# Attention stage of a fused transformer block: routing reordered, last key part evicted in two token ranges, first scores after 8 projection passes, x transposes after those of head 0

## The edit

The tails of the query and key products (the last 64 of 192 columns of each head) are regrouped in the weights so that two banks hold tails of the same partitions, and one eviction instruction takes the tails of two heads from two banks. The last key part is evicted in two token ranges, 21 tokens first; the scores of head 0 wait for the first range alone and stand behind 8 passes of the projection, those of head 1 behind 28. The transposes of x stand behind those of head 0's probabilities. Value part 6 moves from the last step to between queries and keys. The counting for the routing moves ahead of the first query part, the choice of experts is one step later at its start and one earlier at its end, and on GpSimd the ranking and the scatter move ahead of the first layernorm. The sums of squares move from VectorE to ScalarE. The last sequence has a row buffer of its own, `z_last`, and in the last turn its layernorm scale is taken ahead of the scatter of the sequence before. Five of the eight clearings of the slots are issued ahead of the first turn.

```diff
@@ -77,14 +79,13 @@
                 uses += routing[0:1] if s == 5 and follows else []
                 uses += routing[1:2] if s == 6 and follows else []
                 uses += y[0:1] if s == 9 else []
-                uses += [v[s - 4]] if s >= 4 and leads else []
-            uses += q[0:1] if leads else []
-            uses += routing[2:] if follows else []
-            uses += q[1:] + k + v[7:] if leads else []
-            return uses + y[1:]
+                uses += [v[s - 4]] if 4 <= s < 10 and leads else []
+            if not leads:
+                return uses + routing[2:] + y[1:]
+            return uses + (routing[2:] if follows else []) + q + v[6:7] + k + v[7:] + y[1:]
 
         self.lists = {
-            "before": xt + v[:4] + q + k + v[4:],
+            "before": xt + v[:4] + q + v[4:5] + k + v[5:],
             "first": turn(False, True),
             "mid": turn(True, True),
             "last": turn(True, False),
...
@@ -413,7 +419,10 @@
             dst = dst.rearrange("p (n c) -> p n c", c=2 * D)
             src = src.rearrange("p (n k d) -> p n k d", k=2, d=D)
             both = lambda t: t.rearrange("p n (k d) -> p n k d", k=2)
-            return [(both(dst[:, :, 0:256]), src[:, :, :, 0:128]), (both(dst[:, :, 256:]), src[:, :, :, 128:D])]
+            four = lambda t: t.rearrange("p (g b) c -> p g b c", b=2)
+            tails_ = src.rearrange("p n k d -> p (n k) d").rearrange("p (g h b) d -> p g h b d", h=2, b=2)
+            return [(both(dst[:, :, 0:256]), src[:, :, :, 0:128])] + [
+                (four(dst)[:, :, b, 256:].rearrange("p g (h d) -> p g h d", h=2), tails_[:, :, :, b, 128:D]) for b in range(2)]
 
         def runs_of(g):
 
...
@@ -450,6 +463,14 @@
             if part == "after":
                 begin += uses.size("last")
             return ring[(begin + uses.lists[part].index(name)) % GB]
+
+        def tail_banks(part, kind, n):
+
+
+            begin = {"before": 0, "first": uses.size("before")}.get(part, uses.size("before") + uses.size("first"))
+            first = (begin + uses.lists[part].index((kind, n - 1))) % GB
+            assert first + 1 < GB
+            return ring_banks[:, first:first + 2, 2 * SP:2 * SP + S].rearrange("p k s -> p s k")
 
...
@@ -823,14 +846,16 @@
                 normed(7, i)
                 if follows:
                     rms_scale(i - 1)
+                if follows:
+                    rank(i - 1)
+                    if part == "last":
+                        ln2_scale(i)
+                    scatter(i - 1)
                 if two_follow:
                     ln1_start(i + 2)
                     step(rs_polish(0), carry=True)
                     for t in range(2):
                         ln1_apply(t)
-                if follows:
-                    rank(i - 1)
-                    scatter(i - 1)
                 return step.n
 
             pads = [q_h[:, :, ROWS:], q_l[:, ROWS:], q_l1[:], o_l1[:], k_h[:, ROWS:], k_l[:, ROWS:], k_hl[:, ROWS:],
...
@@ -955,13 +979,29 @@
 
             def qk_high(i, part, kind, n):
                 src = use(part, i, (kind, n))
-                src = src[:, 0:3 * SP].rearrange("p (k s) -> p k s", k=3)
+                src = src[:, 0:2 * SP].rearrange("p (k s) -> p s k", k=2)
                 main, pair = (q_h[:, 0, :], q_h[:, 1, :]) if kind == "q" else (k_h, k_hl)
-                r = pair[:, 0:ROWS].rearrange("p (s j) -> p j s", j=HEADS)
-                pairs = main[:, 0:ROWS].rearrange("p (s j) -> p s j", j=HEADS)
-                nc.scalar.copy(pairs[:, :, 2 * n:2 * n + 2], src[:, 0:2, 0:S].rearrange("p k s -> p s k"))
-                nc.scalar.copy(r[0:64, 2 * n, :], src[0:64, 2, 0:S])
-                nc.scalar.copy(r[0:64, 2 * n + 1, :], src[64:128, 2, 0:S]).then_inc(ring_act, 1)
+                by_token = lambda t: t[:, 0:ROWS].rearrange("p (s j) -> p s j", j=HEADS)
+                if part != "before" and (kind, n) == ("k", 3):
+                    a.wait_ge(main_low, i * 4 + 4 + 2 + n // 2 + 1)
+                    ends = tail_banks(part, kind, n)
+                    for tokens in (slice(0, FIRST), slice(FIRST, S)):
+                        if tokens.start:
+                            a.wait_ge(first_low, i + 1)
+                        nc.scalar.copy(by_token(main)[:, tokens, 2 * n:2 * n + 2], src[:, tokens, :])
+                        for half in range(2):
+                            js = slice(2 * (n - 1) + 2 * half, 2 * (n - 1) + 2 * half + 2)
+                            last = nc.scalar.copy(by_token(pair)[0:64, tokens, js], ends[64 * half:64 * half + 64, tokens])
+                        last.then_inc(ring_act if tokens.start else first_high, 1)
+                    return
+                last = nc.scalar.copy(by_token(main)[:, :, 2 * n:2 * n + 2], src[:, 0:S, :])
+                if n % 2:
+                    a.wait_ge(main_low, (0 if part == "before" else i * 4 + 4) + 2 * (kind == "k") + n // 2 + 1)
+                    ends = tail_banks(part, kind, n)
+                    for half in range(2):
+                        js = slice(2 * (n - 1) + 2 * half, 2 * (n - 1) + 2 * half + 2)
+                        last = nc.scalar.copy(by_token(pair)[0:64, :, js], ends[64 * half:64 * half + 64])
+                last.then_inc(ring_act, 1)
 
             def xt_high(i, part, b):
                 src = use(part, i, ("xt", 0))[:, 0:2 * S].rearrange("p (k s) -> p k s", k=2)
...
+
+            def squares(b):
+                a.wait_ge(z_ready, b + 1)
+                for t in range(2):
+                    nc.scalar.activation(square[:, t, :], z_of(b)[:, t, 0:D], ACT.Square,
+                                         accum_out=rms[:, 0, t:t + 1]).then_inc(z_squares, 1)
 
...
@@ -1024,45 +1070,54 @@
                 exps(i, 0)
                 exps(i, 1)
                 for s in STEPS:
-                    if part == "first" and s - 2 < E:
-                        clear_slots(s - 2)
-                    if part == "first" and s == HEADS + 2:
+                    if part == "first" and s in (3, 5, 7):
+                        clear_slots(EARLY_CLEARS + (s - 3) // 2)
+                    if part == "first" and s == 9:
                         clear_out()
-                    if s == 2 and leads:
-                        xt_high(i, part, i + 1)
                     if s < HEADS + 2:
                         probs_t_h(i, s - 2)
                     if s < HEADS:
                         exps(i, s)
+                    if s == 2 and leads:
+                        xt_high(i, part, i + 1)
                     if s == 7 and follows:
                         route_exps(i - 1)
                     if s >= 3:
                         o_high(i, part, s - 3)
                     if s == 5 and follows:
                         zt_evac(part, i, i - 1)
-                    if s >= 4 and leads:
+                        squares(i - 1)
+                    if 4 <= s < 10 and leads:
                         v_evac(i, part, i + 1, s - 4)
                 if leads:
-                    for kind in "qk":
-                        for n in range(4):
-                            qk_high(i, part, kind, n)
+                    for n in range(4):
+                        qk_high(i, part, "q", n)
+                    v_evac(i, part, i + 1, 6)
+                    for n in range(4):
+                        qk_high(i, part, "k", n)
                     v_evac(i, part, i + 1, 7)
 
             a.wait_ge(pads_ready, 2)
             a.wait_ge(const_ready, 11)
+            a.wait_ge(h_loaded, 32)
+            for e in range(EARLY_CLEARS):
+                clear_slots(e)
             xt_high(0, "before", 0)
             for n in range(4):
                 v_evac(0, "before", 0, n)
-            for kind in "qk":
-                for n in range(4):
-                    qk_high(0, "before", kind, n)
-            for n in range(4, 8):
+            for n in range(4):
...
@@ -1223,19 +1278,38 @@
                 return ring_bank(part, name)
 
             def qk_low(i, part, kind, n):
-                src = use(part, i, (kind, n))
-                src = src[:, 0:3 * SP].rearrange("p (k s) -> p k s", k=3)
+                split_ = part != "before" and (kind, n) == ("k", 3)
+                if split_:
+                    v.wait_ge(first_high, i + 1)
+                    src = ring_bank(part, (kind, n))
+                else:
+                    src = use(part, i, (kind, n))
+                src = src[:, 0:2 * SP].rearrange("p (k s) -> p s k", k=2)
                 hm, lm, pair = (q_h[:, 0, :], q_l, q_h[:, 1, :]) if kind == "q" else (k_h, k_l, k_hl)
-                by_chunk = lambda t: t[:, 0:ROWS].rearrange("p (s j) -> p j s", j=HEADS)
+                by_token = lambda t: t[:, 0:ROWS].rearrange("p (s j) -> p s j", j=HEADS)
                 js = slice(2 * n, 2 * n + 2)
-                by_token = lambda t: t[:, 0:ROWS].rearrange("p (s j) -> p s j", j=HEADS)[:, :, js]
```

(151 more changed lines are left out.)

18 lines of the change are left out of this document (7 added, 11 removed).

## What the kernel has to compute

```python
h = concatenate([embed(x), txt], axis=1)
# attention, on layernorm(h)
qkv = x @ W_qkv + b_qkv
q, k, v = split(qkv, 3, axis=-1)
q = q.reshape(b, HEADS, n, HIDDEN); k = k.reshape(b, HEADS, n, HIDDEN); v = v.reshape(b, HEADS, n, HIDDEN)
attn = softmax(einsum('bhqd,bhkd->bhqk', q, k), axis=-1) / HIDDEN ** 0.5
h = h + einsum('bhal,bhlv->bhav', attn, v).reshape(b, n, HEADS * HIDDEN) @ W_proj + b_proj
# experts, on layernorm(h): gate, top 2, slots by running counts up to a capacity, rows scattered to slots
logits = xf @ gate_w.T; top_p, top_i = top_k(softmax(logits), 2)
pos = cumsum(onehot(top_i))[...] - 1; keep = pos < cap
buf = scatter(xf); y = buf + (silu(g) * u) @ w2       # g, u from the normed rows and w13
out = h + sum of w * keep * y[slot]
```

## Where the time went without the edit

| | |
|---|---|
| Time, median of 3 runs | 2187.55 us (2183.1 to 2193.69) |
| Profiled execution | 2189.47 us, its span 2187.7 us |
| Busy share of the span | PE 90%, PEld 86%, DVE 73%, POOL 56%, ACT 54% |
| 130 to 180 us, start of the turns | PE 28.09 of 50 us busy, granted clock 0.74, DMA share 0.84 |
| 500 to 1000 us, steady turns | PE 480.25 of 500 us, DVE 408.56, POOL 328.75, ACT 302.24; clock 1.00 |
| 1640 to 1700 us, end of the turns | PE 41.61 of 60 us, clock 0.91 |
| 1700 to 2187 us, experts | PE 444.88 of 487 us, clock 0.96 |

### Its profile

One profiled execution on the slowest core, in us unless ns is written; L12 is line 12 of the kernel. 1 busy time (PEld: TensorE's weight loads), 2 busy tenths in 40 slices (PEclk: granted clock), 3 DMA queues, 4 the chain that ended last, 5 costly groups with the idle time before them and its releaser, 6 DMA issues.

```text
span 2187.7 us, 59387 instructions
## 1 busy us (share of the span) xinstructions
PE 1977.0 (90%) x17550; PEld 1877.8 (86%) x17550; DVE 1606.8 (73%) x5773; ACT 1188.7 (54%) x3994; POOL 1222.8 (56%) x2823
## 2 busy tenths in 40 slices
PE   3378999999999999999999999999997599999997
PEld 3367898999989899998989999899996499999997
DVE  3444888888888888888888888888876477777774
ACT  2343666566566656656665665666564255555553
POOL 0221666666666666666666666666656245555444
PEclk9686999999999999999999999999999699999999
DMA  9467444544454454444445544544453244444432
GB/s 201 85 193 202 127 124 118 135 123 114 116 135 117 118 136 125 114 115 132 121 118 132 130 112 115 132 122 118 128 132 83 57 76 75 74 74 74 74 48 25
DMA packets 306911, 248.89 MB, mean 114 GB/s; under 512 B 87010, under 2 KB 299585, under 8 KB 306801
## 3 DMA queue, kind: packets, MB, share of 16 engines
q1 hardware_dynamic: 249788, 217.03, 38.6%
q0 software_dynamic: 41984, 19.26, 6.7%
q10 hardware_dynamic: 15093, 12.03, 2.0%
HBM read 121.13 MB, written 108.18 MB: 105 GB/s over the span
## 4 chain that ended last, share of the span: by engine, by line
PE 33%; POOL 30%; issue 23%; DVE 5%; ACT 3%; DMA 3%; POOLq 2%; SPq 0%; ACTq 0%; DVEq 0%
PE bank L1609 29%; POOL slot_rows L783 8%; POOL probs_n L807 4%; POOL probs_n L806 3%; POOL tick L685 2%; PE bank L1774 2%; POOL rs L727 2%; ACT probs L994 2%; DMA bias_raw<-in_L_attn_b_qkv 1%; POOL x_norm L745 1%; PE bank L1907 1%; POOL x_norm L746 1%; POOL rms L753 1%; POOLq L479 1%; POOL out_rows L888 1%
## 5 line engine op out<-in xcount | busy, mean ns | idle before, releaser
L806 POOL TENSOR_TENSOR probs_n<-probs,row_inv 83x128 f32<-83x128 f32 x512 | 207.8, 406 | 245.3 <-DVE row_inv L1336 244.2
L994 ACT ACTIVATE probs<-bank,neg_max 83x165 f32<-83x165 f32 x512 | 197.9, 391 | 192.2 <-DVE neg_max L1331 189.5
L888 POOL DMA_INDIRECT out_rows<-y_out,token_i x128 | 205.6, 1607 | 86.6 <-issue 74.9
L783 POOL DMA_INDIRECT slot_rows<-z_row,slot_i x128 | 220.6, 1724 | 40.3 <-issue 37.3
L1609 PE MATMUL bank<-xt_h,wq_h 128*128 128x166 f32 x768 | 213.3, 278 | 2.0 <-DVE o_l L1352 2.0
L1609 PE MATMUL bank<-xt_l,wq_hb 128*128 128x166 f32 x768 | 213.4, 278 | 0.0
L1609 PE MATMUL bank<-xt_h,wq_l 128*128 128x166 f32 x768 | 213.2, 278 | 0.0
L1609 PE MATMUL bank<-xt_h,wq_hl 128*128 128x166 f32 x768 | 213.1, 278 | 0.0
L1774 PE MATMUL bank<-ident,probs_n 83*128 83x83 f32 x1024 | 142.5, 249 | 77.0 <-DVE pt_h L1343 54.3
L1609 PE MATMUL bank<-xt_l,wq_h 128*128 128x166 f32 x768 | 212.0, 276 | 0.0
L807 POOL TENSOR_TENSOR probs_n<-probs,row_inv 83x126 f32<-83x126 f32 x512 | 211.2, 413 | 0.0
(11 more groups left out here) (257 smaller groups left out, 8140.8 us busy)
## 6 DMA issues: line engine op xcount, KB each, us to landing
v_rows<-v_out SPq DMA_DIRECT2D x128, 288.0 KB, 2.6
v_rows<-v_out SPq DMA_DIRECT2D x128, 240.0 KB, 3.5
v_h<-v_rows SPq DMA_DIRECT2D x64, 384.0 KB
v_l<-v_rows SPq DMA_DIRECT2D x64, 384.0 KB
v_rest<-v_rows SPq DMA_DIRECT2D x192, 126.0 KB
q_h<-q_h SPq DMA_DIRECT2D x32, 330.0 KB, 3.5
slot_rows<-empty_row ACTq DMA_DIRECT2D x8, 1313.0 KB
zs_in<-slot_rows SPq DMA_DIRECT2D x32, 328.2 KB
```

What stands on the lines that cost most here:

```text
L783: pool.indirect_dma_start(out=slot_rows, out_offset=bass.IndirectOffsetOnAxis(ap=slot_i[0:m, t, k:k + 1], axis=0), in_=z_row[0:m, t, :], i ...
L806: nc.gpsimd.tensor_tensor(probs_n[:, g % 2, t, 0:KEYS], main, inv.to_broadcast([T0, KEYS]), ALU.mult)
L888: pool.indirect_dma_start(out=out, out_offset=bass.IndirectOffsetOnAxis(ap=token_i[:, c, t:t + 1], axis=0), in_=y_out[:, c % 2, t, :], in_ ...
L994: nc.scalar.activation(probs[:, g % 3, t, 0:S], src[:, t, 0:S], ACT.Exp, bias=neg_max[:, g, t:t + 1], accum_out=row_sum[:, g, t:t + 1]).th ...
```

## Measured

New time over old: 1.0183, so slower.

The changed kernel takes 2227.02 us (median of 4 runs, 2221.54 to 2240.51) against 2187.97 us: 1.0183 times as long, 95% interval 1.0149 to 1.0217. It is slower by 39 us where 22 us less were forecast.

The account below looks back on a forecast made before the run. The prediction took TensorE to bound the turns: 13 to 22 us regained there, some 4 us at the end and zero for the early clearings made about 22 us off, thus 2166 us, with a range of 2137 to 2198.

Parts of the forecast that it names:

- The turns are bound by TensorE, and its waits stand at the turn's head: In the 32 turns, TensorE's waits for head transposes, 1.75 us a turn, some 56 us in all, cap the gain.
- The scores of head 0 come 1.6 us earlier, and 0.4 to 0.7 us of it is regained in each turn: At the turn's head, scores behind 8 passes instead of 26; with the x transposes, 13 to 22 us regained.
- The x transposes as filler: In the turns, x transposes fill TensorE's waits; counted together with the earlier scores, 0.4 to 0.7 us a turn.
- Relief of VectorE does not count, since it does not bound: Merged tails and sums of squares moved to ScalarE relieve VectorE, which doesn't bound; no gain was credited.
- Some 4 us at the end of the turns: At the end of the turns, where TensorE idled 18 of 60 us, the separate last row buffer saves some 4 us.
- nothing from the early clearings, within 5 us: Ahead of the first turn, early clearings compete with the first value loads; counted as zero, within 5 us.
- GpSimd's layernorm behind the scatter: Rival in the turns: head 0's normalization starts 0.9 us later, about 1 us lost each, 2215 us; chance of slower 0.19.

## Looking back

### Why the prediction was wrong

**The main cause.** The change lengthened the second output projection, and VectorE's program makes the softmax of the next head 0 wait for that projection's end. Two things were put inside the projection: the scores of head 1 (0.79 us) and a wait in front of the scores of head 0 (8 passes to the first score take 1.34 us, of which about 0.72 us are the passes at 0.09 us each; the rest, 0.62 us, is a wait, mostly for the copy of the doubled queries). Together 1.41 us; the addition that closes the projection (`h_mid`) came 1.39 us later, the reciprocals of head 0 behind it 1.40 us, the last transposes of head 0 1.38 us. A turn took 1.57 us more in the mean of 30, 47 us together: 1.39 us in the 23 turns at full granted clock, and in the other seven another 0.7 to 1.1 us, where the clock fell to 0.50 for one stretch, 5.8 us together. With that addition, and the clearing behind it, moved behind the reciprocals of head 0 and the maximum of head 1 on VectorE, and nothing else changed, the kernel took 2191.78 us instead of 2227.02, level with the 2192.19 us of the kernel before in the same comparison. With the scores of head 1 put back behind the projection instead, it took 2200.5 us. No run takes away the 0.62 us wait alone, but the turns of that last run show its price: they lengthen by 1.0 us for each us that the scores of head 0 begin later, and the one turn without the wait takes 47.93 us, against 47.99 before the change.

**The turns are bound by TensorE, and its waits stand at the turn's head.** Right. From the end of the second head's PV to the next second projection, a turn takes 36.05 us before and 36.02 us after; all that moved lies in the remaining 12 to 13.5 us.

**The scores of head 0 come 1.6 us earlier, and 0.4 to 0.7 us of it is regained in each turn.** This is the step that failed, in its size and in its path. The scores came 1.00 us earlier (2.34 to 1.34 us behind the projection's first pass), since the forecast counted passes alone: the copy of the doubled queries, which had landed 0.47 us ahead of that pass in the mean, now landed 1.19 us behind it. And nothing of the 1.00 us reached the transposes. The forecast did name what VectorE must do ahead of the maximum of head 0, the second key range and value part 7, but credited a gain all the same: the maximum came 0.61 us later than before, at 3.85 to 4.04 us in every turn, wherever between 0.76 and 1.97 us the scores began, and with no idle time of VectorE in front of it. Putting the scores of head 1 and that wait inside the projection was counted as nothing; it cost 1.4 us a turn, because the forecast did not look at what stands between the maximum and the reciprocals. There stood an addition that depends on the very projection which the scores had been moved into. In the kernel before, that addition cost little: it began at 4.64 us, the exponentials of head 0 ended at 4.79 us, the reciprocals began at 5.13 us. In the changed kernel the exponentials ended at 5.38 us and the reciprocals began at 6.53 us.

**The x transposes as filler.** They were not moved back alone. With the scores in their old places, the last key part evicted whole as before and the rest of the change kept, TensorE's waits for the transposes of the probabilities are 31.6 us in 1000 us instead of 36.8, but a turn takes 48.02 us against 47.94: no gain that can be seen.

**Relief of VectorE does not count, since it does not bound.** Right. In that same run VectorE was busy for 365.32 of 500 us instead of 408.56, and the turn stayed within 0.08 us. Its order counted, its load did not.

**Some 4 us at the end of the turns, nothing from the early clearings, within 5 us.** The end gained 7.1 us, more than forecast; with `h_mid` moved, with the scores of head 1 put back and with all scores and the ranges put back, the end took 529.1 to 531.1 us instead of 537.8. Which of the edits there brings it was not separated. The stretch up to the first turn's second projection was 4.1 us shorter, within the 5 us; but the same code took 207.6 to 214.3 us there in the changed kernel and the experiments, around the 211.7 us of before, so that no gain is shown.

**If it is slower, GpSimd's layernorm behind the scatter is the reason, at 2215 us.** The direction was right and the time not far off by luck; the reason was not it. The rival assumed a scatter that ends 1 us earlier; it ended 2.6 us earlier (0.33 us behind the projection's first pass instead of 2.93), and in the changed kernel GpSimd idles for 1.63 us between the layernorm and the normalization of head 0, waiting for VectorE's reciprocals. With the layernorm put back ahead of the ranking the kernel took 2423.23 us in one run: the statistics and the ranks on VectorE had been reordered with it, and GpSimd then waits 7.2 us a turn for the statistics, so that this run does not test the layernorm's place alone.

An engine's program order is what made one late result hold another that was ready: in one turn of the changed kernel VectorE sat idle for 1.25 us ahead of that addition, and took the reciprocals only behind it, though their inputs had been ready some 0.3 us before the addition began. The Trainium skill, "PSUM — Partial Sum Buffer", section "Engine vs sequencer instructions", says: "ScalarE/VectorE/GpSimdE queues are strict FIFO." The traces here agree, with that 1.25 us.

### What to carry to other kernels

Before moving work earlier on one engine, follow its result through the program order of each engine that it passes, and at every step list what stands in front of it and what that waits for; here the moved scores delayed an instruction that stood in front of their own consumer. Work that is put inside an accumulation delays the accumulation's end, so everything behind that end must be counted with it. Busy shares do not show this: VectorE was busy for 1487.0 us instead of 1606.8, 7% less, and the kernel was 1.8% slower, while moving two instructions of VectorE's program gave back 1.6%.

### What the runs showed of the hardware

Merging the tails of two heads into one eviction was to halve their cost, or nearly; here is what an instruction takes, by form, 300 to 1600 us, in the kernel before and in the changed one (count, busy us, mean ns, idle before):

```profile
L1237 DVE TENSOR_TENSOR k_hl<-bank,k_hl 64x165 fp32r<-64x165 f32 x218 | 105.6, 485 | 3.0
...
L963 ACT CAST k_hl<-bank 64x165 fp32r<-64x165 f32 x110 | 53.3, 485 | 0.0
```

```profile
L1311 DVE TENSOR_TENSOR q_l<-ring_banks,q_h 64x330 fp32r<-64x330 f32 x106 | 64.4, 608 | 0.7
...
L1311 DVE TENSOR_TENSOR k_hl<-ring_banks,k_hl 64x330 fp32r<-64x330 f32 x54 | 27.1, 502 | 0.7
...
L1003 ACT CAST k_hl<-ring_banks 64x330 fp32r<-64x330 f32 x54 | 25.7, 475 | 2.7
```

For the key tails an eviction of 64x330 takes about as long as one of 64x165 (502 and 475 ns against 485 ns), on both engines: there the merge halves the time outright, not only a fixed part. Before, the 165 written elements of a row stand 8 elements apart; after, they are 165 neighbouring pairs, as far apart. The time went with the number of places that are written, not with the elements. For the query tails of the same shape this holds for one of the two evictions of a pair of banks alone: on VectorE one takes 481 to 486 ns and the other 730 to 735, on ScalarE one about 470 and the other about 750, while 64x165 had taken 476 and 480 ns before, so that the merge saves some 36% there. The Trainium skill, "SBUF — State Buffer", section "Specifications (TRN2)", gives SBUF lines of 16 bytes, with a penalty for each cross to a new line. The key tails agree, as 165 single elements and 165 pairs touch the same number of lines and take the same time, if no pair lies across a line's end. ScalarE writes the query tails 1321 elements behind the start of their buffer, an odd number, so that the pairs of one eviction may lie across the ends of lines and those of the other not; no run here shows where they lie, or varies the distance.
